# A constant matrix prepared at another place in VectorE's start-up, and some semaphores merged

## The edit

`prepare()` moves from the head of VectorE's front to a place behind `split_xn`, ahead of the first `split_tile`. The two memsets that cleared `pk_hi` and `pk_lo` in it stay at the head. Five semaphores go: `w1_step` into `w1_ready` (TensorE now waits for 2), `tiny_ready` into `gates_padded` (ScalarE waits for 2), and three that only counted passed waits into `waits_passed`. Further renamings of the same kind are cut here.

```diff
@@ sem list
-        w1_step = sem("w1_step")
-        x_turn = sem("x_turn")
+        waits_passed = sem("waits_passed")
-        tiny_ready = sem("tiny_ready")
-        no_max_seen = sem("no_max_seen")
-        q_stack_free = sem("q_stack_free")
...
@@ back, TensorE
-                pe.wait_ge(w1_ready, 1)
+                pe.wait_ge(w1_ready, 2)
...
@@ front, ScalarE
-                act.wait_ge(tiny_ready, 1)
+                act.wait_ge(gates_padded, 2)
...
@@ VectorE
-            dve.memset(tiny[:], 1e-6).then_inc(tiny_ready, 1)
+            dve.memset(tiny[:], 1e-6).then_inc(gates_padded, 1)
...
             def prepare():
 
-                dve.memset(pk_hi[:].bitcast(F32), 0.0)
-                dve.memset(pk_lo[:].bitcast(F32), 0.0)
                 dve.wait_ge(early_in, 2 * 16)
                 dve.tensor_copy(head_bf[:], head)
...
             def front(ia):
-                prepare()
+                dve.memset(pk_hi[:].bitcast(F32), 0.0)
+                dve.memset(pk_lo[:].bitcast(F32), 0.0)
                 group_statistics(ia)
...
                 for kc in range(KC):
                     split_xn(ia, kc)
+                prepare()
                 for j in range(2 * HG):
                     for half in range(2):
                         split_tile(ia, j, half)
...
-                dve.tensor_copy(w1_hi[:], w1_in).then_inc(w1_step, 1)
-                dve.wait_ge(w1_step, 1)
+                dve.tensor_copy(w1_hi[:], w1_in).then_inc(w1_ready, 1)
+                dve.wait_ge(w1_ready, 1)
                 dve.tensor_tensor(w1_lo[:], w1_in, w1_hi[:].bitcast(F32), ALU.subtract).then_inc(w1_ready, 1)
```

More of the change, by code:

```diff
@@ L327, in for_residual @@
                 pool.wait_ge(v_mm[0], it * 4 + 4)
-                pool.sem_inc(x_turn, 1)
+                pool.sem_inc(waits_passed, 1)
                 pool.wait_ge(gate_done, it + 1)
@@ L336, in row_of_maxima @@
                 pool.wait_ge(no_max_ready, it + 1)
-                pool.sem_inc(no_max_seen, 1)
+                pool.sem_inc(waits_passed, 1)
                 skip = pool.value_load(no_max[0:1, 0:1], min_val=0, max_val=1)
@@ L400, in back @@
                     sp.wait_ge(qf_mm, it * 2 * H + 2 * H)
-                    sp.sem_inc(q_stack_free, 1)
+                    sp.sem_inc(waits_passed, 1)
                     for j in (1, 2, 3):
@@ L609, in begin @@
                 pe.wait_ge(no_max_ready, it + 1)
-                pe.sem_inc(no_max_seen, 1)
+                pe.sem_inc(waits_passed, 1)
                 skip = pe.value_load(no_max[0:1, 0:1], min_val=0, max_val=1)
@@ L1154, in maxima @@
                 dve.wait_ge(no_max_ready, ia + 1)
-                dve.sem_inc(no_max_seen, 1)
+                dve.sem_inc(waits_passed, 1)
                 skip = dve.value_load(no_max[0:1, 0:1], min_val=0, max_val=1)
```

## The computation

```python
def _L0_conv_ref(x, gn_w, gn_b, qkv_w, qkv_b, proj_w, proj_b):
    ...
    xn = _group_norm(xf, gn_w, gn_b)          # 32 groups of 8 channels, statistics per image
    qkv = jnp.einsum('oc,bct->bot', qkv_w, xn) + qkv_b[None, :, None]
    ...                                       # softmax attention, 8 heads of 32
    return (xf + h).reshape(b, c, *spatial)

def _L1_attn_ref(x, Wqkv, Wout, bout, proj):
    ...
    q_prime = jnp.exp(jnp.einsum('bhnd,fd->bhnf', q, proj))   # proj: 128 features x 32
    k_prime = jnp.exp(jnp.einsum('bhnd,fd->bhnf', k, proj))
    ...
```

## Where the time went without the edit

| what | us |
|---|---|
| median of 3 runs (1593.27 to 1594.64) | 1593.3 |
| profiled execution: its own time | 1590.59 |
| profiled execution: its span | 1588.8 |
| busy: PE / DVE / ACT / POOL | 1343.9 / 1182.2 / 945.6 / 62.8 |
| SyncE issues the load of x's first half | 0.76 |
| GpSimd issues the load of x's second half | 1.28 |
| SyncE issues the load of layer 0's weights, for which it waited for x's first half | 4.36 |
| ScalarE starts to round these weights, for 1.48 us | 8.85 |
| ScalarE starts its guess of the reciprocal deviation | 17.50 |
| TensorE starts the first projection | 22.42 |
| SyncE issues the first copy into a stack | 29.69 |
| TensorE starts the first score | 47.62 |

### Profiler output for the unedited kernel

One profiled execution on the slowest core, in us unless ns is written; L12 is line 12 of the kernel. 1 busy time (PEld: TensorE's weight loads), 2 busy tenths in 40 slices (PEclk: granted clock), 3 DMA queues, 4 the chain that ended last, 5 costly groups with the idle time before them and its releaser, 6 DMA issues. The chain is left out here.

```text
span 1588.8 us, 23841 instructions
## 1 busy us (share of the span) xinstructions
PE 1343.9 (85%) x9155; PEld 764.5 (48%) x9155; DVE 1182.2 (74%) x1959; ACT 945.6 (60%) x1275; POOL 62.8 (4%) x69
## 2 busy tenths in 40 slices
PE   4999999899989999899989998999999999711233
PEld 3436653476337633764366535663476337301223
DVE  5698669966987689867986798679876985467712
ACT  3684768566855687568847684768566865302112
POOL 2000000000000000000000000000000000000351
PEclk9999999999999999999999999999999999755568
DMA  4501470057003620454024601570047103120249
GB/s 139 140 1 53 105 190 1 28 117 177 27 28 80 152 89 1 108 115 126 1 76 100 172 1 33 115 196 6 28 105 175 41 1 81 53 72 0 63 93 379
DMA packets 64821, 137.85 MB, mean 87 GB/s; under 512 B 13104, under 2 KB 34352, under 8 KB 64704
## 3 DMA queue, kind: packets, MB, share of 16 engines
q1 hardware_dynamic: 56000, 108.19, 27.0%
q0 software_dynamic: 8704, 28.09, 5.5%
HBM read 33.97 MB, written 26.77 MB: 38 GB/s over the span
## 5 line engine op out<-in xcount | busy, mean ns | idle before, releaser
L845 ACT ACTIVATE probs<-ps 128x1024 f32<-128x1024 f32 x512 | 492.7, 1033 | 63.7 <-PE ps L539 59.2
L1239 DVE TENSOR_TENSOR dacc<-dacc,probs 128x1024 f32<-128x1024 f32 x320 | 368.6, 1220 | 0.0
L539 PE MATMUL ps<-q_st,k_st 97*128 97x512 f32 x1024 | 314.2, 427 | 16.8 <-issue 8.5
L539 PEld LDWEIGHTS ps<-q_st,k_st 97*128 97x128 f32 x1024 | 171.0, 188 | 238.1 <-ACT probs L845 169.9
L573 PE MATMUL ps<-probs,v_sb 128*32 128x512 f32 x2048 | 272.2, 603 | 0.0
L1208 DVE RECIPROCAL rec<-ps 128x512 f32<-128x512 f32 x32 | 107.4, 3358 | 54.1 <-PE ps L553 54.1
L573 PEld LDWEIGHTS ps<-probs,v_sb 128*32 128x32 f32 x2048 | 44.0, 108 | 100.7 <-issue 81.6
L831 ACT ACTIVATE v_sb<-ps 128x512 f32<-128x512 f32 x64 | 38.1, 596 | 83.0 <-PE ps L441 82.4
L433 PE MATMUL ps<-xn_hi,w_hi 128*128 128x512 f32 x256 | 82.8, 405 | 5.3 <-ACT xn_hi L857 5.1
L956 ACT ACTIVATE probs<-ps 128x512 f32<-128x512 f32 x128 | 69.0, 594 | 23.5 <-PE ps L738 23.3
L579 PE MATMUL ps<-h_sb,wp_sb 128*128 128x512 f32 x128 | 66.2, 654 | 18.5 <-DVE h_sb L1215 18.5
(11 more groups left out here) (225 smaller groups left out, 2038.1 us busy)
## 6 DMA issues: line engine op xcount, KB each, us to landing
q_st<-hi SPq DMA_DIRECT2D x256, 128.0 KB, 2.4
k_st<-hi SPq DMA_DIRECT2D x128, 128.0 KB, 2.3
q_st<-lo SPq DMA_DIRECT2D x128, 128.0 KB, 2.4
k_st<-lo SPq DMA_DIRECT2D x64, 128.0 KB, 2.3
t_sb<-in_x POOLq DMA_DIRECT2D x8, 1024.0 KB, 5.2
t_rows<-t_tok SPq DMA_DIRECT2D x8, 1024.0 KB, 4.9
ln_rows<-t_sb SPq DMA_DIRECT2D x8, 1024.0 KB, 7.4
out<-t_out SPq DMA_DIRECT2D x16, 512.0 KB, 12.9
```

Of the source, the lines that this page charges most:

```text
L539: mm = pe.matmul(ps[:, 2 * (n % BANKS) + i, :], k_st[0:STACK + 1, h, kt * P:kt * P + P], q_st[0:STACK + 1, h, half * HALF:half * HALF + HA ...
L845: act.activation(probs[:, n % RING, :], two_banks(2 * (n % BANKS)), ACT.Exp, scale=QK_SCALE).then_inc(exp_done, 1)
L1239: ins = dve.tensor_tensor(acc, acc, probs[:, n % RING, :], ALU.add)
```

## Measured

New time over old: 0.9965, so close to no change.

The changed kernel takes 1587.37 us, the median of 13 runs (1583.54 to 1591.69), against 1593.27 us of 13 runs before (1589.83 to 1596.32). The ratio is 0.9965, with a 95% interval of 0.9954 to 0.9976. That is 5.9 us less, 3.8 to 7.3 by the interval: faster by a little over a third of a per cent.

What follows compares the result with a forecast made beforehand. At the start nothing overlaps the first image's front, so what the statistics gain, the kernel gains: 5.3 less 0.4 if held, 6.5 less 0.4 if not; 5.2 us taken, giving 1588.1 us, range 1586.2 to 1590.2.

Steps and rivals of the forecast that it cites:

- The statistics can start when x has landed: VectorE's front, first image: with the preparation gone, the last two of four statistics, about 1.25 us, end near 7.55.
- The small tensor-by-scalar step behind them may be held: VectorE after the statistics: begins near 7.8, 6.5 us earlier, or is held until 8.92, 5.3 us earlier; held likelier.
- The preparation, put into a gap of 2.10 us: VectorE behind x's low parts: preparation takes 2.75 us in all, so the first split tile comes 0.65 us later.
- The delay hardly moves the second split tile: Second split tile, which starts SyncE's copies at 29.69, hardly moves; TensorE's tiles may lose up to 0.5 us.
- the 0.4 in the sum: Loss subtracted from the gain at the small step, 5.3 us if held or 6.5 us if not.
- The merged semaphores bring nothing: Semaphores across the engines: the merged ones guard waits long since passed, so they change the time by nothing.
- The rival in which the statistics are themselves held by the memset: Start: statistics end at 11.4, delayed first split shifts tiles and copies; no gain, 1593.5 us; within 0.2% given 0.14.

## Review

### Why the prediction was right

The time was forecast rightly and for the right reason; one step on the way had its cause wrong, and its size fits by luck.

The kernel got faster because the group statistics of the first image no longer stand behind the preparation of layer 1's matrix: they begin at 4.32 us instead of 11.58, and TensorE's first projection at 16.91 instead of 22.42. With the preparation moved and no semaphore merged, the first projection starts at 16.91 and 16.90 us in two traces, and the kernel took 0.9979 (interval 0.9965 to 0.9994) and 0.9960 (0.9946 to 0.9973) of the time before in two groups of runs. With the semaphores merged and nothing moved the projection starts at 22.42, exactly as before. In four traces of these two kernels that have the move, with and without the merging, the first score comes at 42.26 to 43.41 us, 4.2 to 5.4 us earlier than the 47.65 before. The measured gain, 5.9 us with 3.8 to 7.3 as its interval, agrees with that. The forecast was 5.2 us, 1588.1 against the measured 1587.37. Eight traces are read in what follows: one of the kernel before, two of the whole change, two of the move alone, one of the merging alone, and two variants of the whole change, one with half of GpSimd's memset taken from the start, one with the preparation put behind all of VectorE's split tiles.

- *The statistics can start when x has landed, the last two of the four near 6.3 us, and are done near 7.55.* They were done at 7.51 in the profile after. But the landing is not fixed: over six traces with the move, the second pair of statistics began between 6.22 and 8.02. The forecast took one landing time from one trace as if it were a constant.
- *The small tensor-by-scalar step behind them may be held until GpSimd's memset of a row of ones ends at 8.92, so 5.3 us are won rather than 6.5.* It was held: begun at 7.74, 8.29, 8.53 or 8.54 in four traces, it ended at 8.94 in each. With the memset cut to half, over at 5.51, it began at 8.13 and took 0.17 us. The gain at its end was 5.52 us, 0.2 above the forecast. By its own rows the forecast's figure is 14.29 less 8.92, 5.37 us; the rest is that the held step ends 0.02 us after the memset and not 0.17 after it. The Trainium skill, page "SBUF — State Buffer", section "Who interferes with whom", states that a cast or a `tensor_scalar` of VectorE can use a pair of ports that it shares with GpSimd, that the engine which starts first holds it for its whole instruction, and that `tensor_reduce` on this chip never contends. The trace agrees: the reduction at 7.55 us took 0.16 us beside the memset, and the `tensor_scalar` after it 1.20.
- *The preparation, put into a gap of 2.10 us, delays the first split tile by 0.65 us.* (A split tile is VectorE's low part of a 128x512 tile that TensorE has projected.) Right to the hundredth: the tile came 4.86 us earlier where the projection came 5.51 earlier. The preparation took 2.80 us where 2.75 was forecast.
- *The delay hardly moves the second split tile; TensorE's tiles may lose up to 0.5 us to it, taken as 0.4 in the sum.* This step failed, in its cause, and no row stood behind the 0.4. Of the 5.51 us won at the projection the second tile lost 0.65 in the first profile of the whole change, but its wait ends with ScalarE in every trace, not with the preparation. With the preparation behind all split tiles the second tile began at 23.40 us and the first score at 42.28, with it in front of them (the move alone) at 23.52 and 42.26: the term for the preparation is at most 0.12 us at that tile and nothing at the score, as far as two traces show it. In its place stands the moment at which TensorE leaves its slow pace (two matmuls of 128x512 in 1.05 us instead of 0.62), which the forecast left out: these matmuls run at the fast pace from 22.02 and 22.13 us in those two traces, and only from 23.79 in the first profile of the whole change. With the same start of the projection, 16.9 us, the second tile begins anywhere from 23.40 to 23.99 over four traces. It starts SyncE's copies into the stacks, and in all eight traces the first score comes 17.7 to 18.3 us after the first copy. From the projection to the first score 0.12 to 0.75 us of the gain were lost in the four traces named above, around the 0.4 of the sum: the size fits by luck. The second tile begins 6.15 and 6.43 us after the first projection in the two traces without the move and 6.49 to 7.08 in the six with it; whether the earlier start itself keeps TensorE longer at the slow pace stays open.
- *The merged semaphores bring nothing.* No gain is shown. Merging alone gave a ratio of 0.9988, with an interval of 0.9976 to 1.0001. Whole change and move alone, beside each other, took 1588.81 and 1586.93 us. A small effect can't be excluded.
- *The rival in which the statistics are themselves held by the memset, and the delayed first split tile shifts the copies, so that 2.9 us gained less 3 lost leave nothing,* fell. The two pairs of statistics took 1.28 and 1.29 us beside the memset, and all four together 2.47 before, when it was over. The first copy came 4.86 us earlier. No row stood behind the 3 us lost, and by these terms the rival's time is 1593.4 us, where the forecast has 1593.5.

From the first score on, the gain is carried but no longer visible to the tenth in one pair of traces, here the profiles before and after the whole change. Heads of the first image done: 4.5 us earlier in the profiled pair. Load of the last image for its residual: 4.1 us. Store of the last gates: 6.0 us. End: 7.3 us. The work between is the same. In the first image this wandering goes with TensorE's clock, as the view of windows shows, from the first score to the point where the heads are done: length, busy times (PE, PEld, DVE, ACT, POOL), granted clock, DMA share, GB/s. First the changed kernel:

```profile
42.89:129.11 86.22, 82.98 (x465) 31.82 (x466) 72.13 (x60) 64.58 (x70) 0.00 (x0) 0.96 0.19 48
```

and then the move alone (no semaphore merged), in its first trace:

```profile
42.26:130.89 88.63, 82.84 (x466) 31.57 (x466) 73.52 (x61) 65.06 (x71) 0.74 (x1) 0.96 0.19 47
```

Over eight traces this stretch takes 85.3 to 86.1 us where the mean granted clock is 1.00 (three traces), and 86.2 to 88.6 where it is 0.96 to 0.98 (five). Among the five the clock does not order the lengths (0.96 stands beside both 86.2 and 88.6 us), so that it is the only cause is not shown. That is a range of 3.3 us for the same 465 or 466 matmuls in one image of eight, over half of the whole gain.

### What to carry to other kernels

Work that only waits for constants does not belong at the head of an engine that the first statistics need: put it where that engine waits anyway, and look whether the gap holds it. Here a gap of 2.10 us took 2.80 us of work at no cost that showed at the first score; put still later, the same work made TensorE wait 0.60 us. Work that a start waits for, with nothing beside it to hide it, was worth nearly its full length here: 5.5 us at the first projection, 5.9 us in the whole time. When a gain is a third of a per cent, prove it at a mark early in the trace, here the first projection and the first score, and take the total from many runs: a single pair of spans was off by 1.4 us here.

### What the runs showed of the hardware that was not expected

- A memset of one partition, 1x8192, holds GpSimd for 6.92 us (1x4096: 3.51), and a VectorE tensor-by-scalar step on 128x2 numbers waits for its end: 1.20 us for a step of 0.17. The statistics (0.64 us for each, 0.62 without the memset) and the reduction (0.16 us) ran beside it undisturbed.
- This hold steadies the start: the small step ends at 8.94 us although the second half of x was there anywhere from 6.2 to 7.0. Only at 8.0 did a late landing show through.
- TensorE's slow pace at the start (1.05 us for two matmuls of 128x512, later 0.62) ends at no fixed distance from its first projection. That projection began at 16.9 in four traces, and by the durations of the matmuls the pace rose between 21.3 and 22.0 in one of them (preparation behind all split tiles) and between 23.0 and 23.8 in another (the whole change). The view of windows lists a granted clock of 1.00 for 20 to 25 us in the changed kernel, where two matmuls still took 1.05 us; there the pace is read from the durations.
- In the changed kernel the granted clock fell after the first score. TensorE had waited 1.67 us for the stacks before it. In two other traces it had waited 1.13 and 1.33 us there, and the clock stayed at 1.00 from 41 to 56 us, so that the wait brings the fall is not shown. The windows of the next stretches, with the granted clock third from the end:

```profile
43.00:47.00 4.00, 4.00 (x14) 2.12 (x18) 0.49 (x1) 3.38 (x4) 0.00 (x0) 0.63 0.82 219
47.00:51.00 4.00, 4.00 (x16) 1.36 (x12) 3.06 (x4) 2.42 (x4) 0.00 (x0) 0.52 1.01 245
51.00:55.00 4.00, 4.00 (x28) 1.53 (x21) 3.77 (x4) 3.16 (x4) 0.00 (x0) 1.00 1.04 260
```

At 0.63 and 0.52, so mostly at the lower of the two levels (1.2 GHz), TensorE retires 14 and 16 matmuls in 4 us; at 1.00 (2.4 GHz) it retires 28. The kernel before had such a stretch too, but during its value projections (0.50 from 41 to 44 us), and its first score still came 17.96 us after the first copy, within the 17.7 to 18.3 of all eight traces.
